# One-key attention: group 0 normalised by VectorE, and two rings of stacked queries cleared earlier in the fill

**Profiler page.** The page is one execution under the profiler, slowest core; times in us unless marked ns, Lnnn a source line. Parts: engine busy times, 40 slices in busy tenths (PEclk is TensorE's granted clock), DMA queues, the critical chain, the costliest instruction groups (busy, mean ns, idle before and its releaser), DMA issues. The chain is left out here.

```text
span 1463.4 us, 28781 instructions
## 1 busy us (share of the span) xinstructions
PE 1190.8 (81%) x10239; PEld 830.6 (57%) x10239; DVE 992.5 (68%) x2052; ACT 713.8 (49%) x1388; POOL 445.4 (30%) x423
## 2 busy tenths in 40 slices
PE   4999678989766369999999816983899976999997
PEld 2666456777555259999966504831455532665664
DVE  5999567887774746666655475685788775657654
ACT  4778454564334124444444323144366656656742
POOL 1322165564322024554444311174343211000000
PEclk9999889999995569999999955555999988999999
DMA  7666359566502812232232181002734503034031
GB/s 287 230 237 238 139 91 161 101 123 106 80 10 103 360 66 95 91 96 90 93 97 73 51 313 59 2 1 64 170 74 82 89 2 117 16 130 137 24 131 30
DMA packets 99300, 163.12 MB, mean 111 GB/s; under 512 B 14678, under 2 KB 63514, under 8 KB 97884
## 3 DMA queue, kind: packets, MB, share of 16 engines
q1 hardware_dynamic: 91964, 142.40, 34.9%
q0 software_dynamic: 6816, 18.62, 4.0%
q10 hardware_dynamic: 384, 0.26, 0.1%
HBM read 109.69 MB, written 51.38 MB: 110 GB/s over the span
## 5 line engine op out<-in xcount | busy, mean ns | idle before, releaser
L1676 DVE TENSOR_TENSOR r_sim<-r_pS,r_causal 128x512 f32<-128x512 f32 x128 | 86.4, 683 | 43.9 <-PE r_pS L1586 43.1
L1107 POOL DMA_INDIRECT expert_results<-mt_yout,m_deliver x71 | 70.2, 989 | 148.4 <-ACT mt_yout L1247 91.4
L3100 ACT ACTIVATE q_ex<-q_pE 128x512 f32<-128x512 f32 x128 | 75.2, 601 | 74.0 <-PE q_pE L2732 73.3
L3404 PE MATMUL s_pY<-s_w,s_hh 128*128 128x256 f16 x576 | 99.9, 273 | 8.0 <-DVE s_hl L3624 6.6
L2829 DVE TENSOR_REDUCE q_mx<-q_pS 128x4 f32<-128x512 f32 x128 | 85.3, 683 | 30.7 <-PE q_pS L2711 30.0
L1100 POOL DMA_INDIRECT mt_xin<-token_rows,m_fetch x71 | 76.6, 1079 | 81.9 <-POOLq L788 60.6
L3476 ACT ACTIVATE s_h<-s_pU,s_b 128x512 f32<-128x512 f32 x72 | 49.4, 686 | 81.4 <-PE s_pU L3390 81.3
L3617 DVE TENSOR_TENSOR s_hc<-s_h,s_spread_share 128x512 f32<-128x512 f32 x64 | 44.2, 690 | 65.3 <-ACT s_h L3476 65.3
L3404 PE MATMUL s_pY<-s_w,s_hl 128*128 128x256 f16 x288 | 78.5, 273 | 0.0
L1143 PE MATMUL mt_pU<-mt_xh,m_w 128*128 128x256 f16 x400 | 74.9, 275 | 1.5 <-DVE mt_xl L1310 1.5
L1143 PE MATMUL mt_pV<-mt_xh,m_w 128*128 128x256 f16 x400 | 74.4, 274 | 0.0
(11 more groups left out here) (626 smaller groups left out, 3621.2 us busy)
## 6 DMA issues: line engine op xcount, KB each, us to landing
s_spread_share<-shares SPq DMA_DIRECT2D x32, 512.0 KB, 6.0
a_pf<-in_L_ffn_W SPq DMA_DIRECT2D x24, 512.0 KB, 6.4
m_w<-split_w SPq DMA_DIRECT2D x6, 2048.0 KB, 19.3
split_w<-a_ph SPq DMA_DIRECT2D x24, 256.0 KB, 3.8
split_w<-a_pl SPq DMA_DIRECT2D x24, 256.0 KB, 4.2
r_kstack<-k_bounce SPq DMA_DIRECT2D x48, 128.0 KB, 4.0
r_qstack<-q_bounce SPq DMA_DIRECT2D x48, 128.0 KB, 5.3
q_Q<-m_bounce SPq DMA_DIRECT2D x24, 256.0 KB, 7.2
```

The source lines that it names most:

```text
L1107: pool.indirect_dma_start(results[:, :], bass.IndirectOffsetOnAxis(ap=deliver[:, at:at + 1], axis=0), yout[n % 2][:, a, :], None).then_inc ...
L1676: dve.tensor_tensor(sim[n % SIMS][:, :].rearrange("p (h t) -> p h t", t=S), pS[n % 2][:, :].rearrange("p (h t) -> p h t", t=S), repeat(tab ...
L3100: act.activation(ex[n % RING][:, :], pE[n % 2][:, :], ACT.Exp, scale=ATT).then_inc(s["exp"], 1)
L3404: last = pe.matmul(pY[:, b, :], (hh, hl)[x][k % RING][:, b * S:(b + 1) * S], W2[y][:, j, :], start=(j == 0 and n == 0 and b % 2 == 0), sto ...
```

**Timings so far.**

| what | before |
|---|---|
| median of 3 runs | 1466.16 us (1466.07 to 1466.36) |
| the profiled execution | 1465.25 us, span 1463.4 us |
| mean granted TensorE clock | 0.889 of full speed |
| busy share: PE, DVE, ACT, POOL | 81%, 68%, 49%, 30% |
| this stage begins | at about 994.3 us of the span |
| first group's transposes | start at 1004.42 us |
| load of a stack from HBM, issue to landing | 7.2 us (median) |

**Computes.**

```python
# x (32, 128, 256); H = 16, hd = 16
xn = _layernorm(x, axis=-1)
qp = (xn @ Wq + bq).reshape(B, H, S, hd)
kp = ctx @ Wk + bk
vp = ctx @ Wv + bv
att = jax.nn.softmax(jnp.einsum('bhsd,btd->bhst', qp, kp) / 16.0, axis=-1)
out = jnp.einsum('bhst,btd->bhsd', att, vp)
x = x + out.transpose(0, 2, 1, 3).reshape(B, S, D)
```

**Patch.** Group 0's four rows of normalised tokens are computed by VectorE, in the steps -47 to -44, and no longer by GpSimd. VectorE's clearing of `Q[2]` moves from step -25 to step -35, where it stands behind the row statistics of group 1. ScalarE's clearing of `Q[1]` moves from step -27, behind group 0's values, to step -36, behind the high halves of group 0's turned rows. `Q[0]` is still cleared by ScalarE ahead of all steps.

```diff
@@ VectorE
+                def norm_first(b):
+                    if b == 0:
+                        dve.wait_ge(s["rstd"], 1)
+                    dve.tensor_scalar(xn[:, b, :], X[:, b, :], rs.mean[:, b:b + 1], rstd[:, b:b + 1],
+                                      ALU.subtract, ALU.mult).then_inc(xn_done, 1)
+
...
-                    if i * UNITS + u == -25:
+                    for b in range(GB):
+                        if i * UNITS + u == -47 + b:
+                            norm_first(b)
+                    if i * UNITS + u == -35:
                         dve.memset(whole(Q[2]), 0.0).then_inc(cleared[2], 1)
@@ ScalarE
                         take_v(g)
-                        if g == 0:
-                            clear(1)
+                    if i * UNITS + u == -36:
+                        clear(1)
@@ GpSimd
                     for b in range(GB):
                         g = due(i, u, -47 + b)
-                        if g is not None:
+                        if g is not None and g > 0:
                             norm(g, b)
```

**Outcome.** The kernel needs nearly the same time, 0.22% less.

| | before | after |
|---|---|---|
| median of 20 runs each | 1465.96 us | 1462.29 us |
| ratio to before, 95% interval | | 0.9978, 0.9970 to 0.9985 |
| span of the profiled execution | 1463.4 us | 1462.2 us |
| mean granted clock | 0.889 | 0.888 |

The change gains 3.7 us by the medians, 2.2 to 4.4 us by the interval of the ratio. The forecast was 1461.9 us, a gain of 4.3 us.

The account below looks back on a forecast made before the run. The full stage was taken as bound by TensorE, so an earlier first product lasts to the end. With group 0's stack landing as the limit, 4.3 us are gained: 1466.2 - 4.3 = 1461.9 us, range 1460.0 to 1464.0.

Parts of the forecast that it names:

- the stage is bound by TensorE once full: Full stage: TensorE busy 19.5 of 20 us, so an earlier first product of the stacked queries lasts to the end.
- VectorE takes 1.5 us for four rows: Group 0's rows: GpSimd's 4.88 us become about 1.5, about 3 us of VectorE work is displaced; first projection gains 2.3 us.
- both clearings fit between the start of the first projection and the taking of its result: Ahead of group 1's projection: both clearings fit into roughly 3.9 us, where TensorE had idled 5.9 us.
- group 1's projection starts near 1017: Group 1's projection: starts near 1017 instead of 1023.3 and ends near 1021.5, 6 us earlier.
- the landing of group 0's stack then takes over: Stack load issued at 1015.9, about 7 us to landing; first product near 1023.3, 4.3 us gained, bounded by 2.3 and 6.
- a slower kernel would come, if at all, from VectorE's clearing slowing GpSimd's rows of group 1: The 3.5 us clearing also holds up group 0's low halves; first product about 1.5 us later, 1467.7 us; chance of slower 0.03.

Follow-up runs that it names:

- the change with the context behind the stack: Against the change, the two transfers of group 1's context are issued behind the load of group 0's stack instead of ahead of it; 1462.17 us.

**Why the prediction was right.**

The time was forecast at 1461.9 us and measured at 1462.29; the gain was forecast at 4.3 us and measured at 3.7 (2.2 to 4.4). The main cause of the gain: VectorE has group 0's normalised rows ready in 1.38 us where GpSimd took 4.88, and the first product of the stacked queries starts 4.2 us earlier, 29.2 us after the stage's start instead of 33.4. (All times below are counted from the stage's first memset, in one profile of each kernel.) Of that, 3.0 us are the normalising: alone, with both clearings left late, it brought the product to 30.4 and the kernel to 0.9984 of before. The other 1.2 us are the clearings, which brought none without it: with GpSimd normalising and the clearings early, the product stood at 33.8 and the kernel at 1.0010. In the time itself the clearings' share is not clear of the noise (0.9978, 0.9970 to 0.9985, with them; 0.9984, 0.9975 to 0.9992, without). Most steps held, and one missed:

- That the stage is bound by TensorE once full, so that what the fill gives lasts to the end. It held for most of the lead, which was 4.2 us at the first finished sample and 4.7 at the eighteenth of 32. In the one profile it then fell to 2.8 us, with 1.2 us of the fall in a longer wait for a 4 KB transfer of maxima. Three further kernels that moved the normalising or the clearings lost 1.5 to 2.7 us in the same part, in one profile each, so the fall does not look like a chance of that one execution; two others lost 0.2 and 0.8, and the kernel before with a short load 0.8. The cause stays open. The forecast had nothing for this.
- That VectorE takes 1.5 us for four rows but displaces about 3 us of its own work, hidden until then, so that the first projection gains 2.3 us and not 3.5. Measured: 1.38 us, and 2.8 us gained. The mechanism is right: VectorE's low halves of the weights and its statistics now stand behind the rows, and the transposes came 3.6 us earlier, the projection only 2.8.
- That both clearings fit between the start of the first projection and the taking of its result. Right for ScalarE, done 12.6 us into the stage and needed at 13.9. VectorE's ran until 15.7, and the low half of the queries started at 15.6, about 1.1 us after their high half was there. It cost nothing at the store of the queries, which waits for the second half. TensorE's projection of the keys waited 0.47 us for that low half; the load of the stack came later still and hid it.
- That group 1's projection starts near 1017 in the times of the trace before (22.6 us into the stage) and ends near 1021.5 (27.1), 6 us earlier. This step missed at its end. The start was right, at 22.5. But in the profile of before TensorE's clock rose in the middle of this projection, from half to full (1.2 to 2.4 GHz; granted 0.50 in its first 3.0 us, 0.99 in its last 1.7); in that of the change it stayed at half speed up to its last product (0.50, then 0.52). The projection took 6.1 us instead of 4.7 and ended 28.6 us into the stage, 5.0 us earlier than before's 33.6. That it did not decide is because the load came 0.58 us later still.
- That the landing of group 0's stack then takes over and sets the first product 28.9 us into the stage, 4.3 us ahead of before. Right, and the step that makes the number: the product waits for that load, 0.58 us in the profile, and is 4.2 us ahead. Its two terms were each off and made up for each other, which is luck: the issue moved up by 3.1 us, not 2.3, and the load took 8.6 us from its first issue, not 7.4. The forecast took the time of one transfer, 7.2 us in the median; the product waits for the last of three, issued over 0.9 us. That the load holds back what the clearings free is shown by shortening it. With a quarter of the load, early clearings without VectorE's normalising went from 1.0010 to 0.9980 of before, the product from 33.8 to 30.0 us; in the kernel before, the same short load changed nothing (1.0000).
- That a slower kernel would come, if at all, from VectorE's clearing slowing GpSimd's rows of group 1. They ran side by side for 3.1 us, and GpSimd took 4.84 us for its four rows, as against 4.83 us for the same rows before, without the clearing beside them. The Trainium skill, "SBUF — State Buffer", section "Summary: rules for kernel authors", lets VectorE block GpSimd only in its two-port mode, or with two SBUF inputs while GpSimd reads SBUF; a memset that reads nothing did not, as the trace shows.

**What to carry to other kernels.**

Where a fill hangs on two conditions, write both down with their times: here "TensorE is through the second group's projection" and "the first group's stack has landed". Moving work off one of them (the clearings, 3.6 us) is worth only what the other leaves over; speeding up the head that both descend from (the first group's normalising, 3.5 us shorter) moves both, by what is saved there less what is displaced on the engine that takes it over (2.8 us at the first projection). To find out whether a load is what holds, shorten it with and without the edit: in the kernel before it did nothing, with the clearings early it brought the first product forward by 3.8 us.

**What the runs showed of the hardware.**

- The same load of 768 KB in three transfers took 8.56, 9.08 and 10.05 us from its first issue to the product that waited for it, in the change, in the change with the context behind the stack, and with the early clearings alone. A condition that rests on such a load was uncertain by 1.5 us here.
- The same projection of group 1, behind the same 1.9 us of idle time, found the clock rising about 3 us after its start in the profiles of the early clearings alone, of the change with the short load and of the change with the context behind the stack (granted 0.50 ahead of it, 1.00 behind), and not before its last product, 5.5 us after its start, in that of the change. A product of 512 columns costs 0.43 us to the next at half speed and 0.21 at full.
- Moving both clearings early, by themselves, made the kernel 0.1 to 2.8 us slower with a first output 0.2 us earlier. A small lead gained in a fill does not have to reach the end.
